# Mixture-of-experts phase: sorting by token tile for all 16 experts instead of by expert pair for all tokens

### What is the reference?

```python
pe = softmax(posembed @ pos_w + pos_b)                    # 16 experts x 192
y = moe_mlp(h, sg_w, su_w, sd_w)                          # shared expert
for i in range(16):
    gate_feature = h * pe[i] @ gate_w + gate_b            # tokens x 192
    gate_weight, gate_idx = top_k(gate_feature, 96)
    gate_weight = softmax(gate_weight)
    gathered = take_along_axis(h, gate_idx)
    y = y + moe_mlp(gathered * gate_weight, eg_w[i], eu_w[i], ed_w[i])   # silu(x@gw) * (x@uw) @ dw
yn = (y - mean(y)) * rsqrt(var(y) + 1e-6) * ln_g + ln_b
return silu(yn @ m1_w + m1_b) @ m2_w + m2_b
```

### What was edited?

The loop is turned round: one pass of the network now sorts one token tile for all 16 experts, in two groups of 8 slots. There are nine passes instead of eight; the ninth, of the half tile of 64 tokens, puts two experts into the partitions of one slot and has two groups of 4. The matrices of tile t-1 run during the sort of tile t, the shared expert and eight expert pairs being nine hooks; expert weights (576 KB a pair) are loaded for each tile and pair, 72 loads in two buffers instead of 8 in one. The expert sum of a tile stays in PSUM over all nine hooks. Norm and mixing layers of tile t-2 run during the sort of tile t. All gate matrices are scaled before the sort. The product of softmax weight and carried value moves from VectorE to GpSimd, in four parts a tile. Loops over pairs become unrolled code.

```diff
-GROUPS = [FULL + 1, FULL]
+NG, NE, EPAIRS = 2, E0 // 2, E0 // 2
-            gate_e = bufs["gate_e"] = sb("early_gate_e", [H2 + 1, 2, 2, D])
+            gate_e = bufs["gate_e"] = sb("early_gate_e", [H2 + 1, 2, E0, D])
-        pairs = [[sb(f"moe_pairs{u}{g}", [P, 2, D, n]) for g, n in enumerate(GROUPS)] for u in range(2)]
+        pairs = [[sb(f"moe_pairs{u}{g}", [P, 2, D * NE]) for g in range(NG)] for u in range(2)]
+            def per_group(t):
+                return NE if t < FULL else NE // 2
                 def _(sp):
-                    with sp.Fori(0, PAIRS0) as q:
-                        sp.wait_ge(downed, (q + 1) * NT)
-                        sp.dma_start(expert_w[:, :, :], dram["expert_w"][bass.ds(q * 2, 2), :, :] ...
+                    for t in range(RT):
+                        for k in range(EPAIRS):
+                            n = t * EPAIRS + k
+                            if n >= 2:
+                                before = divmod(n - 2, EPAIRS)
+                                sp.wait_ge(downed, mlp_count(before[0], before[1] + 1) + 1)
+                            sp.dma_start(expert_w[n % 2][:, :, :], dram["expert_w"][2 * k:2 * k + 2, :, :] ...
                 def _(pool):
+                    def weight_payload(t, quarter):
+                        ...
+                        pool.wait_ge(exped, t * E0 + (quarter + 1) * some)
+                        nc.gpsimd.tensor_tensor(weight[:, quarter * some:(quarter + 1) * some, :],
+                                                weight[:, quarter * some:(quarter + 1) * some, :],
+                                                ranks(t, g)[:, 1, 0:K0, r:r + some].rearrange("p c r -> p r c"),
+                                                ALU.mult).then_inc(used, 1)
+                    for t in range(RT):
                         for s, stage in enumerate(STAGES):
...
+                            if t and 5 <= s < 9:
+                                weight_payload(t - 1, s - 5)
                 def _(pe):
+                    def tail_norm(t):      # mlp_ps: centred by centre_w (2x2 matmuls), then mean of squares
+                    def tail_mix(t):       # turn_ps: two mixing layers
...
+                    for t in range(RT):
+                        if t >= 2:
+                            tail_norm(t - 2)
+                            tail_mix(t - 2)
+                        for k in range(SLOTS):
+                            if t < LAST and k < EPAIRS:
+                                gate(t + 1, k, gate_ps, (t + 1) * EPAIRS + k)
+                            if t:
+                                if k:
+                                    turn(t - 1, k - 1)
+                                    down(t - 1, k - 1)
+                                up(t - 1, k, 0, [mlp_ps])
+                                up(t - 1, k, 1, [mlp_ps])
+                        if t:
+                            down(t - 1, EPAIRS)
                 def _(act):
+                    def beside(t, s, g):   # tile t-2: take_total at stage 0, square 1, root (Sqrt) 2, mix_silu 7
+                                           # tile t-1: 16 exponentials at 3 to 6, weigh 7 to 11, then unturn, gate_silu
+                                           # tile t+1: carry at 15 and 21, take_gates
                 def _(dve):
-                        if more:
-                            dve.wait_ge(gates, (p + 1) * NT)
-                            scale_gate(p + 1)
+                    for k in range(EPAIRS):
+                        for m in range(2):
+                            for e in (2 * k, 2 * k + 1):
+                                last = nc.vector.tensor_scalar(gate_e[0:H2, m, e, :], gate_w[0:H2, m, :],
+                                                               pe_t[:, m, e:e + 1], None, ALU.mult)
-                            if s == 3 and not shared:
-                                weights(1 - u, p)
+                            if t and s == 6:
+                                invert(t - 1)
+                            if t >= 2 and s == 2:
+                                tail_scale(t - 2)
+                            if t >= 2 and s == 8:
+                                update(t - 2)
-                            if part == 0 and t:
-                                add_up(p - 1, t - 1)
-                        for count in (compared, flagged, marked, lowered):
-                            nc.vector.sem_clear(count)
-                        nc.vector.sem_inc(restarted, 1)
-            layernorm_phase(nc, "moe_ln", total, scratch, keep, 1e-6, ln[:, 0:2], ln[:, 2:4])
-            ...                            # the block of the two mixing layers over all tokens
```

More of the change, by code:

```diff
@@ L703, in moe_phase @@
 def moe_phase(nc, dram, keep):
-    hidden, normed, scratch, ident = keep["hidden"], keep["normed"], keep["scratch"], keep["ident"]
+    hidden, normed, ident, mean_w = keep["hidden"], keep["normed"], keep["ident"], keep["mean_w"]
     with ExitStack() as ctx:
         sb = memory(nc, ctx)
-        total = sb("moe_total", [H2, 2, TP])
-        rows = sb("moe_rows", [P, D, RT])
-        pairs = [[sb(f"moe_pairs{u}{g}", [P, 2, D, n]) for g, n in enumerate(GROUPS)] for u in range(2)]
[L714 to L720, removed]
+        rows = sb("moe_rows", [P, RT, D])
+        pairs = [[sb(f"moe_pairs{u}{g}", [P, 2, D * NE]) for g in range(NG)] for u in range(2)]
+        held = [sb(f"moe_held{g}", [P, 2, K0 * NE]) for g in range(NG)]
+        less_by = [sb(f"moe_less_by{g}", [P, K0 * NE]) for g in range(NG)]
+        weight = sb("moe_weight", [P, E0, K0])
+        negated = sb("moe_negated", [P, E0])
+        weight_sum = sb("moe_weight_sum", [P, E0])
+        inverse = sb("moe_inverse", [P, E0])
+        picked = sb("moe_picked", [P, E0, K0])
@@ L797, in moe_phase @@
         with ExitStack() as inner:
[L800 to L809, removed]
@@ L810, in moe_phase @@
-            NG = len(GROUPS)
+            gate_ps, turn_ps, mlp_ps, total_ps = [inner.enter_context(nc.psum_tensor(f"moe_{n}_ps", [P, 512], F32))
+                                                  for n in ("gate", "turn", "mlp", "total")]
+            swap = [inner.enter_context(nc.psum_tensor(f"moe_swap{g}", [P, 1024], F32)) for g in range(NG)]
+            (scaled, gates, keys, carried, compared, flagged, lowered, marked, swapped, less, exped, inverted, used,
+             weighed, turned, unturned, upped, silued, multiplied, downed) = semaphores(
+                nc, inner, "moe", "scaled gates keys carried compared flagged lowered marked swapped less exped "
+                "inverted used weighed turned unturned upped silued multiplied downed")
@@ L835, in places, with mlp_count @@
                 return at(start), at(start + d), blocks, length * n
[L837 to L850, removed]
             def hook(s):
[L854 to L859, removed]
+                k, part = divmod(s - FIRST, EVERY)
+                return (k, part) if 0 <= k < SLOTS else (None, None)
+            def mlp_count(t, k):
+                return t * SLOTS + k
             with nc.Block() as block:
@@ L889, in _, with gate @@
+                    pool.wait_ge(swapped, RT * STEP)
+                    for quarter in range(4):
+                        weight_payload(LAST, quarter)
                 @block.tensor
                 def _(pe):
-                    def gate_bank(q, t, bank, free):
-                        if not isinstance(free, int) or free > 0:
+                    def gate(t, k, bank, free):
+                        if free > 0:
                             pe.wait_ge(keys, free)
[L895 to L900, removed]
-                        last.then_inc(gates, 1)
@@ L908, in turn, with up @@
                         last.then_inc(turned, 1)
[L910 removed]
+                    def up(t, k, h, banks):
                         n = width(t)
[L913 to L914 removed]
+                        c = mlp_count(t, k)
+                        free = 2 * c + h + 1 - len(banks)
+                        if free > 0:
                             pe.wait_ge(multiplied, free)
[L916 removed]
+                        if k and h == 0:
+                            w = t * EPAIRS + k - 1
+                            pe.wait_ge(weights_in[w % 2], 16 * (w // 2 + 1))
+                            pe.wait_ge(unturned, w + 1)
+                        for a in range(2):
@@ L917, in up @@
                             for j in range(2):
-                                out = banks[h % len(banks)][0:H2, (2 * c + j) * n:(2 * c + j + 1) * n]
-                                if isinstance(q, int) and q < 0:
-                                    unit = c * 2 * D + (2 * h + j) * H2
+                                out = banks[h % len(banks)][0:H2, (2 * a + j) * n:(2 * a + j + 1) * n]
+                                if k == 0:
+                                    unit = a * 2 * D + (2 * h + j) * H2
@@ new lines, in down @@
+                        last.then_inc(downed, 1)
```

(156 more changed lines are left out.)

420 lines of the change are left out of this document (160 added, 260 removed).

### What did one profiled run look like?

How to read it: one execution, slowest core, us unless ns; L and a number is a source line. 1 busy time by engine, 2 the same in 40 slices (tenths; PEclk the granted TensorE clock), 3 DMA queues, 4 the chain that set the end, 5 groups by cost and what they waited for, 6 DMA issues and landing times. The chain is left out here.

```text
span 2848.8 us, 26396 instructions
## 1 busy us (share of the span) xinstructions
PE 1460.7 (51%) x7920; PEld 1252.8 (44%) x7920; DVE 2103.2 (74%) x2188; ACT 1536.9 (54%) x2542; POOL 876.6 (31%) x685
## 2 busy tenths in 40 slices
PE   5897155144234324414504424422337889849994
PEld 3665154144234324414404413422336567638883
DVE  1673899999999999999989999999983367411111
ACT  1233665776676776676676677676662333213431
POOL 0000444444444444444444444444430000031112
PEclk7756566555556556556556555655557855569997
DMA  7000000000000000000000000000000000046662
GB/s 231 1 0 1 0 0 1 8 1 0 9 0 1 10 0 0 9 0 0 0 10 1 0 9 0 0 9 0 0 9 1 1 0 0 1 178 239 264 238 97
DMA packets 37679, 94.72 MB, mean 33 GB/s; under 512 B 7689, under 2 KB 29953, under 8 KB 33218
## 3 DMA queue, kind: packets, MB, share of 16 engines
q0 software_dynamic: 8192, 68.12, 6.3%
q1 hardware_dynamic: 24482, 21.97, 2.7%
q10 hardware_dynamic: 4896, 3.34, 0.4%
HBM read 77.35 MB, written 16.07 MB: 33 GB/s over the span
## 5 line engine op out<-in xcount | busy, mean ns | idle before, releaser
L881 POOL TENSOR_TENSOR moe_less_by<-moe_pairs 128x576 f32<-128x576 f32 (+7 forms) x576 | 805.4, 1401 | 1316.7 <-DVE moe_pairs L1173 1002.0
L1170 DVE COPY_PREDICATED moe_pairs<-moe_swap,moe_pairs 128x1152 f32<-128x1152 int32 (+7 forms) x576 | 856.5, 1487 | 60.8 <-ACT moe_swap L1074 59.9
L1072 ACT ACTIVATE moe_held<-moe_pairs 128x1152 f32<-128x1152 f32 (+12 forms) x576 | 648.4, 1126 | 387.7 <-DVE moe_pairs L1173 382.8
L1173 DVE COPY_PREDICATED moe_pairs<-moe_swap,moe_held 128x1152 f32<-128x1152 int32 (+12 forms) x576 | 816.4, 1417 | 19.8
L926 PE MATMUL moe_mlp_ps<-moe_picked_t,moe_expert_w 96*96 96x128 f32 (+1 forms) x1080 | 232.9, 388 | 521.6 <-DVE moe_product L1132 512.0
L1074 ACT ACTIVATE moe_swap<-moe_less_by 128x576 f32<-128x576 f32 (+7 forms) x576 | 373.4, 648 | 151.4 <-POOL moe_less_by L881 148.8
L926 PEld LDWEIGHTS moe_mlp_ps<-moe_picked_t,moe_expert_w 96*96 96x96 f32 x1080 | 203.8, 254 | 543.7 <-DVE moe_product L1132 528.3
L944 PE MATMUL moe_total_ps<-moe_product,moe_expert_w 96*96 96x128 f32 (+1 forms) x1152 | 220.3, 372 | 131.4 <-DVE moe_product L1132 130.1
L944 PEld LDWEIGHTS moe_total_ps<-moe_product,moe_expert_w 96*96 96x96 f32 x1152 | 202.7, 243 | 149.6 <-DVE moe_product L1132 149.5
L907 PE MATMUL moe_turn_ps<-ident,moe_picked 128*96 128x128 f32 x136 | 39.7, 384 | 410.0 <-ACT moe_picked L1043 337.9
L907 PEld LDWEIGHTS moe_turn_ps<-ident,moe_picked 128*96 128x96 f32 x136 | 24.3, 186 | 416.0 <-issue 411.3
(11 more groups left out here) (232 smaller groups left out, 2062.7 us busy)
## 6 DMA issues: line engine op xcount, KB each, us to landing
ex_w<-in_ex_w POOLq DMA_DIRECT2D x34, 1764.5 KB, 10.0
x_slots<-zeros SPq DMA_DIRECT2D x1, 4992.0 KB, 17.3
y_slots<-zeros SPq DMA_DIRECT2D x1, 4992.0 KB, 32.6
moe_expert_w<-in_expert_w SPq DMA_DIRECT2D x8, 576.0 KB, 4.3
ex_x<-x_slots POOLq DMA_DIRECT2D x34, 96.0 KB, 7.5
y_slots<-ex_y ACTq DMA_DIRECT2D x34, 96.0 KB, 1.7
patches<-in_patches SPq DMA_DIRECT2D x2, 864.0 KB, 8.5
out<-ex_h_rows SPq DMA_DIRECT2D x2, 384.0 KB, 3.1
```

What stands on the lines that cost most here:

```text
L881: nc.gpsimd.tensor_tensor(by, high[:, 0], low[:, 0], ALU.subtract).then_inc(compared, 1)
L1072: nc.scalar.activation(dst, low[:, :, 0:alive], ACT.Copy).then_inc(marked, 1)
L1170: nc.vector.copy_predicated(low, spread(flags.unsqueeze(1), [P, 2, blocks, span]), high).then_inc(lowered, 1)
L1173: nc.vector.copy_predicated(high[:, :, 0:alive], spread(flags[:, 0:alive].unsqueeze(1), [P, 2, alive, span]), aside).then_inc(swapped, 1)
```

### What were the times without the change?

| | us |
|---|---|
| time, median of 3 runs | 2848.99 (2848.65 to 2851.84) |
| profiled execution, its own time | 2850.45 |
| span of its trace | 2848.8 |
| VectorE busy | 2103.2 (74%) |
| ScalarE busy | 1536.9 (54%) |
| TensorE matmul busy | 1460.7 (51%) |
| GpSimd busy | 876.6 (31%) |

### What was predicted before the run?

The prediction took VectorE to bound the sort. About 90 us less in the sort and 38 less behind it made about -130 us, so 2718 us, 8 times in 10 between 2670 and 2770.

### What happened to the run time?

The edit saved 4.5% of the run time.

| | before | after |
|---|---|---|
| time, median, us | 2848.82 | 2720.83 (2719.84 to 2722.41) |
| ratio, 95% interval | | 0.9549 (0.9533 to 0.9566) |
| span of the trace, us | 2848.8 | 2718.2 |
| VectorE busy in the span, us | 2103.2 | 1994.3 |

The account below looks back on a forecast made before the run.

Parts of the forecast that it names:

- That VectorE bounds the sort, and that work taken off it counts one for one: In the sort: VectorE is busy 1669 of 1771 us, so work taken off it shortens the time one for one.
- That groups of 9 becoming groups of 8 saves 45 to 50 us of copies: Predicated copies in the sort: 8-wide groups cost less than 9-wide; with the ninth pass, some 45 to 50 us less.
- That the adding to the total, the gate scaling and the weight products leave VectorE, about 100 us: VectorE in the sort: these three kinds of work, with their waiting, go from it, about 100 us less.
- Up to 23 us of waiting: Gate scaling inside the sort: up to 23 us of waiting goes from VectorE along with 16 us of work.
- about 40 us of new waits: In the sort: half-width copies leave GpSimd and ScalarE too little time, ScalarE changes functions more; together about 40 us back.
- 90 were predicted: The sort as a whole: savings less what comes back shorten it by about 90 us net.
- 8 us were counted for the scaling: Ahead of the sort: scaling the gates there brings back 8 us.
- That 65 us are left behind the sort, paced by the weight loads: Behind the sort: nine hooks paced by 4.3 us weight loads, then norm and mixing; 65 us in place of 103.
- The way that was named to a slower end: In each of nine passes: GpSimd's products or ScalarE's table changes break group alternation, 20 us new waits, about 2900 us; slower 0.05.

### Why was the prediction right in its total, and wrong in two of its terms?

**Main cause.** The sort is bound by VectorE, and the change took 89 us of work off it there: busy time in the sort fell from 1727.3 to 1638.0 us, idle time from 105.0 to 84.4, and the sort from 1832.2 to 1722.4 us. That is 110 of the 131 us by which the traced execution became shorter (2848.8 to 2718.2 us). The work is predicated copies, 41 us less for the same number of values in groups of 8 in place of 9 and 8, and the adding to the total, weight products and gate scaling, 67 us less, against some 16 us that came in (by records of single instructions, which overlap by a few us).

**That VectorE bounds the sort, and that work taken off it counts one for one.** The first half is right: it is busy for 94% of the sort. The second is a little too strong: with 27.4 us of weight products moved back from GpSimd to VectorE alone, the sort lengthened by 19.7 us and the kernel by 22.6, and the copies waited 7.3 us less for ScalarE's flags. Whether the work filled those waits or the lighter GpSimd shortened them is open.

**That groups of 9 becoming groups of 8 saves 45 to 50 us of copies.** Nearly right: the copies took 1672.9 us before and 1631.5 after, 41.4 less, with 144 copies more. The reason is the shape, as the number of values copied is the same. With a ninth slot put back into one group of each full tile, VectorE's busy time rose by 147 us; the added data alone, at the 8-wide rate, would be 85 by estimate, which leaves 62 for the shape. The copy of the shortest runs took 1451 ns nine wide and 972 ns eight wide. Each copy also has a fixed part of about 0.15 us (an estimate from 714 ns for 512 and 1851 ns for 1536 values in a partition), 21 us for the 144 further copies, and 62 less 21 is what was saved.

**That the adding to the total, the gate scaling and the weight products leave VectorE, about 100 us.** The kinds are right, the sum a little high: with the idle time at them they took 41.9, 21.4 and 25.1 us of the sort, 88 in all. Up to 23 us of waiting were counted with the gate scaling, but 15.1 of them lie ahead of the first copy, outside the sort.

**That about 40 us of new waits come back inside the sort.** This term was mis-sized. Within the sort the copies' waits fell by 2.3 us (80.6 to 78.3) and those of the expert products rose by 3.4. The ninth pass, of half width, in which GpSimd and ScalarE were thought to fall behind, left VectorE idle for 15.0 of its 117.6 us, against 8.7 us in a full pass on average: 6 us more and not 40. Scaling all gates ahead of the sort cost nothing that shows: it takes 7.4 us while ScalarE fills the buffers, and the sort began 5.4 us earlier than before. So the sort fell by 110 us where 90 were predicted: the waits were put nearly 40 us too high and 8 us were counted for the scaling, against savings put some 18 us too high.

**That 65 us are left behind the sort, paced by the weight loads.** Wrong in size and in reason: it took 84.0 us, of which 14.9 went to the norm and mixing of the last full tile with the softmax weights of the half tile beside it, about 57 to the nine hooks, and 12 to the norm and mixing of the half tile. Nine weight loads of 4.3 us would be 39 for the hooks, so the miss lies there. A third weight buffer and TensorE's earlier order changed nothing (2720.79 us against 2720.83, 6.13 us an expert pair against 6.07), so neither the loads nor the order set the pace.

What did is TensorE's clock. The half tile's products have 64 columns, and the granted clock stayed at 0.50, the lower level of 1.2 GHz, for all of that stretch, where it was 0.99, the upper level of 2.4 GHz, in the 128-column stretch of the kernel before. With the products widened to 128 columns by filler, the clock rose to 1.00, a pair took 4.67 us in place of 6.07, the hooks about 47 us and the whole stretch 73.1: the lower clock cost at least 10.9 of the 19 us by which the forecast missed. What 64 columns would take at the upper level, no run shows, so the other 8 us stay open. The page "TensorE: Matmul & The Clock Gate" of the Trainium skill says under "Part 1: The HAM clock gate" that the lower clock is the default and activity releases it. The trace agrees in the two levels, and shows the release in the widened kernel (0.50 up to 2033 us, 1.00 from about 2034 on); in the 64-column stretch there was none, with TensorE busy for 39.2 of 42.5 us, where the widened stretch at 1.00 has it busy for 27.6 of 32.7.

**The total.** 2718 us was predicted and 2720.8 measured, but the forecast put 20 us too little gain into the sort and 19 us too much behind it, and the two misses cancelled. The size was right partly by chance. The way that was named to a slower end, new waits of 20 us in each pass, did not happen.

### What carries over to other kernels?

Where one engine is busy for nine tenths of a loop, count what leaves that engine and price the shapes of what stays by rows of the same shape, not by data alone. Don't price waits by a guess of what the other engines may do; here ScalarE and GpSimd took on 38 and 55 us more work in the sort, and VectorE's idle time there fell from 105.0 to 84.4 us. A tail that is halved in width is not halved in time: look up at which clock its matmuls will run, from a row of a like stretch.

### What did the runs show of the hardware?

In the stages of shortest runs (96 runs to a copy, 4 to 10 values of 32 bits long) the predicated copy took 564 ns with runs of 4 and 984 with runs of 8 in the changed kernel (982 without the 12 copies of the half tile, whose runs differ), 1451 with runs of 9 and 1426 with runs of 10 where the first group of the full tiles was widened by one and by two slots:

```profile
L1261 DVE COPY_PREDICATED moe_pairs<-moe_swap,moe_pairs 128x768 f32<-128x768 int32 x108 | 106.2, 984 | 12.5 <-ACT moe_swap L1186 12.4
...
L1261 DVE COPY_PREDICATED moe_pairs<-moe_swap,moe_pairs 128x384 f32<-128x384 int32 x12 | 6.8, 564 | 1.0 <-ACT moe_swap L1186 1.0
```

From 4 to 8 it rose by 420 ns; another 420 would make 1404 for 12, an estimate, so runs of 9 and of 10 cost about what 12 would by it. The page "SBUF — State Buffer" of the Trainium skill states under "Specifications (TRN2)" that SBUF has lines of 16 bytes, which is four such values; the four measured times agree with a cost by lines touched, but no run here measured 12, or moved the start of the runs. The other surprise is the clock: filler columns that doubled the columns of most matmuls behind the sort shortened that stretch from 84.0 to 73.1 us (the kernel took 2708.6 us in place of 2720.8). Why the clock rose in one stretch and not in the other is not settled by these runs. And the per-tile reciprocal of 96x128 took 932 ns, more than twice the product over 96x256 (421 ns).
